# A decoder layer on one core: the scan's decay products, exponential and spreading one step ahead, and a fused state update

## The chip, the cores and the metric

The kernel runs on one core of a Trainium2 chip. Its engines work side by side, each through its own list of instructions in order, and wait for each other by semaphores: TensorE (PE in the profile; its weight loads are PEld), VectorE (DVE), ScalarE (ACT), GpSimd (POOL) and SyncE (SP), which only issues DMA here. The metric is the device time of one execution in microseconds; lower is better. Before the change it is the median of three runs.

## The reference

Two sequences of 1024 tokens of width 256 go through one decoder layer: a Mamba-2 mixer with a gated MLP, a cross attention over 77 context tokens, and a second gated MLP with integer weights, each with a residual and a layer norm. The part that the change touches is the state-space scan of the mixer, 8 heads of 64 columns, with a state of 128 rows for each head:

```python
def step(h, inputs):
    dA_t, dt_t, B_t, x_t, C_t = inputs
    dBx = jnp.einsum('bh,bn,bhp->bhpn', dt_t, B_t, x_t)
    h = h * dA_t[:, :, None, None] + dBx
    y = jnp.einsum('bhpn,bn->bhp', h, C_t)
    return (h, y)
```

After it, `y` gets a skip term `D * x`, is multiplied by `silu(z)`, normalised and projected from 512 to 256 columns.

## The kernel before

The 2048 tokens are 16 tiles of 128. The stages follow one another over the whole input: context keys and values, input projection with convolution, the scan, the first MLP, the queries, the attention over 16 tiles, the second MLP.

The scan is written in chunks of 128 tokens. A step n handles one chunk of one of the two sequences; the sequences take turns (b = 0 and 1), so there are 16 steps, and the state of one sequence is needed again two steps later. Steps 0 and 1 are written out; steps 2 to 15 are a loop of seven rounds of two steps each, on every engine (`steps`, L98 to L104). Step n does, besides small things:

- **Spreading** (POOL, `spread_decay`, L547): the log decays of the tile are copied (L551) and spread over a masked 128 x 2048 tile `a_upper` (L553), which lies in `parts`.
- **Decay products** (PE, L1514 to L1519): four matmuls of `later_high` with `a_upper` into PSUM banks 0 and 1.
- **Exponential** (ACT, L815) of these 1024 columns in place, and on DVE their product with the masked Gram matrix, the **mask** (L1133), which gives `decay`.
- **Inter product** (PE, L1525): `C` times the state before the chunk, two passes of 512 columns; it needs `cb_step`, which ACT copies (L813).
- **Intra products** (PE, L1539): eight heads, `decay` times `xdt`.
- **State**: POOL weighs `xdt` (L563), PE forms the gain (L1532, after the transposes), DVE adds it to the state (L1146) and multiplies the state with the tile's decay (L1149).
- **Finishing step n-1**: POOL adds the skip (L569) and DVE sums and gates (L1108, L1113); PE transposes the result (L1499), ACT copies it (L789) and squares it (L792), DVE splits off the low part (L1101), PE **projects** it (`project_gated`, 12 matmuls of 256 columns at L1382), and ACT copies the projection to `mixed` (L797).

All matmuls that go through a helper have line L1382, so that the operands tell them apart: `parts,later_high` are the decay products, `wout_high` and `wout_low` the projection, `work` with 512 columns the inter product and the gain.

The order on an engine is written out by hand. On PE a step is: decay products of n, inter product of n, transposes of n-1, gain of n-1, intra products of n, projection of n-1. On ACT: copy of `cb_step` for n, exponential of n, then `finish_step(n - 1)`, whose last instruction, the copy to `mixed`, waits for the projection of n-1. The next instruction on ACT is the copy of `cb_step` for n+1, and the inter product of n+1 waits for it (`pe.wait_ge(cb_copied, n + 1)`).

Of the kernel before, what the change touches and what calls it, by code (L numbers as in the profile page):

```python
# [97 lines left out]
def steps(engine, first, count, peeled=1, last=0):  # L98


    yield from range(first, first + peeled)
    with engine.Fori(first + peeled, count - last) as i:
        yield i
    yield from range(count - last, count)  # L104


def need(engine, semaphore, count):

    if not isinstance(count, int) or count > 0:
        engine.wait_ge(semaphore, count)  # L110
# [11 lines left out]
def decoder_program(nc, d):  # L122
# [8 lines left out]
    with ctx:  # L131
# [4 lines left out]
        def sem(name):  # L136
            return ctx.enter_context(nc.semaphore(name))
# [169 lines left out]
        def bank(k, n=512):  # L307
            return psum[:, 512 * k:512 * k + n]
# [27 lines left out]
        xdt_ready, xw_ready, xd_ready = sem("xdt_ready"), sem("xw_ready"), sem("xd_ready")  # L336
        inter_filled, intra_filled, gain_filled = sem("inter_filled"), sem("intra_filled"), sem("gain_filled")
        y_decayed, y_skipped, y_summed = sem("y_decayed"), sem("y_skipped"), sem("y_summed")
        state_decayed, state_ready = sem("state_decayed"), sem("state_ready")
        gated_ready, gated_squared = sem("gated_ready"), sem("gated_squared")  # L340
        wout_high_ready, wout_low_ready, gatedT_split = sem("wout_high_ready"), sem("wout_low_ready"), sem("gatedT_split")
        gatedT_filled, gatedT_ready = sem("gatedT_filled"), sem("gatedT_ready")
# [70 lines left out]
        def per_row(a, n):  # L413

            return a.unsqueeze(1).broadcast_to([P, n, a.shape[1]])

        def step_of(c, b):

            return BATCH * c + b, CHUNKS * b + c
# [56 lines left out]
        def _(pool):  # L476
# [96 lines left out]

            pool.wait_ge(conv_filled, CONV_TILES * BLOCKS)
            pool.wait_ge(z_filled, TILES)
            for c in steps(pool, 0, CHUNKS):
                for b in range(BATCH):
                    n, tile = step_of(c, b)
                    last = step_of(c, 0) if b else step_of(c - 1, BATCH - 1)
                    spread_decay(n, tile)  # L580
                    if isinstance(n, int) and n == 0:
                        pool.wait_ge(taps_done, PAIR_TAPS * PAIRED * BLOCKS)
                        pool.wait_ge(halo_done, 1 + PAIRED * (BLOCKS - 1))
                        pool.wait_ge(t_filled, 6 * BLOCKS)
                        nc.gpsimd.memset(state, 0.0).then_inc(state_zeroed, 1)
                        pool.wait_ge(t_drained, 5 * BLOCKS)
                    else:
                        weigh_state(n - 1, last[1])
                        add_skip(n - 1)
                        pool.wait_ge(y_skipped, n)  # L590
                    nc.gpsimd.tensor_tensor(xd, xtok[:, tile, :].rearrange("p (h e) -> p h e", h=SSM_HEADS), skip, ALU.mult) \
                        .then_inc(xd_ready, 1)

            first = slice(0, BLOCK_TILES)
            pool.wait_ge(gated_squared, step_of(BLOCK_TILES - 1, 0)[0] + 1)
# [78 lines left out]
        def _(act_e):  # L674
# [129 lines left out]
            act_e.wait_ge(taps_done, PAIR_TAPS * PAIRED * BLOCKS)  # L804
            act_e.wait_ge(halo_done, 1 + PAIRED * (BLOCKS - 1))
            act_e.wait_ge(t_filled, 6 * BLOCKS)
            for c in steps(act_e, 0, CHUNKS):
                for b in range(BATCH):
                    n, tile = step_of(c, b)
                    last = step_of(c, 0) if b else step_of(c - 1, BATCH - 1)  # L810

                    need(act_e, gain_filled, n - 1)
                    nc.scalar.copy(cb_step[:, b], cb[:, tile]).then_inc(cb_copied, 1)  # L813
                    act_e.wait_ge(decay_filled, n + 1)
                    nc.scalar.activation(decay_psum, decay_psum, ACT.Exp).then_inc(decay_ready, 1)  # L815
                    if not (isinstance(n, int) and n == 0):
                        finish_step(n - 1, last[1])

            def square_hs(i):

# [139 lines left out]
        def _(dve):  # L960
# [159 lines left out]
            for c in steps(dve, 0, CHUNKS):  # L1120
                for b in range(BATCH):
# [20 lines left out]
                    if not first:  # L1142

                        dve.wait_ge(gain_filled, n)
                        dve.wait_ge(state_decayed, n)
                        nc.vector.tensor_tensor(state[:, 1 - b], bank(5).rearrange("p (h e) -> p h e", e=HEAD_DIM),  # L1146
                                                state[:, 1 - b], ALU.add).then_inc(state_ready, 1)
                    need(dve, state_ready, n - 1)
                    nc.vector.tensor_tensor(state[:, b], state[:, b], per_head(edges[:, 1, tile, :], HEAD_DIM), ALU.mult) \  # L1149
                        .then_inc(state_decayed, 1)  # L1150

            def mixer_sum(i, between=None):

# [224 lines left out]
        def _(pe):  # L1378
# [127 lines left out]
                                              (wout_high[:, k, :], wout_low[:, k, :])) for k in range(INNER // P)]) \  # L1506
                    .then_inc(mixed_filled, 1)

            for c in steps(pe, 0, CHUNKS):
                for b in range(BATCH):  # L1510
                    n, tile = step_of(c, b)
                    first = isinstance(n, int) and n == 0

                    pe.wait_ge(a_upper_ready, n + 1)  # L1514
                    need(pe, mask_ready, n)
                    for h in range(2):
                        heads = slice(h * SSM_HEADS // 2, (h + 1) * SSM_HEADS // 2)
                        last = product(bank(h), [(later_high, a_upper[:, part, heads, :]) for part in range(2)])
                    last.then_inc(decay_filled, 1)  # L1519

                    pe.wait_ge(cb_copied, n + 1)
                    pe.wait_ge(state_zeroed, 1)
# [15 lines left out]
                    for h in range(SSM_HEADS):  # L1538
                        last = nc.tensor.matmul(bank(4)[:, h * HEAD_DIM:(h + 1) * HEAD_DIM], decay[:, h, :], xdt[:, h, :],  # L1539
                                                start=True, stop=True)  # L1540
                    last.then_inc(intra_filled, 1)
                    if not first:
                        project_gated(n - 1)
            transpose_gated(TILES - 1)
# [286 lines left out]
```

## Time and profile before

| what | value |
|---|---|
| median of 3 runs | 620.65 us (618.70 to 623.22) |
| the profiled execution | 618.48 us, of which the span from first to last instruction is 616.6 us |
| PE busy | 532.7 us (86% of the span) |
| PE weight loads | 453.2 us (73%) |
| DVE busy | 395.1 us (64%) |
| ACT busy | 268.0 us (43%) |
| POOL busy | 243.6 us (40%) |
| chain that ended last | PE 68%, DVE 14%, issue 5%, ACT 5%, POOL 5% |
| mean granted clock of TensorE | 0.951 |

Busy time is summed over one engine's instructions of all stages. The chain is followed back from the last instruction to whatever released each step, so that its shares say where the time went. In the timeline a row is a start, a duration, the engine, the line, the operation, the tile written and the tiles read; a bracket at its end gives the engine's idle time before it and what ended that.

### The profile page before, as it was taken

To read this page: it belongs to the slowest core of one execution; us is meant where nothing else is said; L and a number is where in the kernel's file an instruction comes from. 1 tells how busy PE (TensorE), PEld (TensorE's weight loads), DVE (VectorE), ACT (ScalarE), POOL (GpSimd) and SP (SyncE) were. 2 spreads that over 40 slices of the span, in tenths; PEclk is the share of its full clock that TensorE was granted. 3 is DMA by queue.
4 is the path that set the end of the run, shared out by engine and by line. 5 is a ranking of instruction groups with operands and counts; after the bars stand their busy time and mean duration, and the time that the engine had idled before them with its cause. 6 is when DMAs were issued, how large, how long until landed. Compare 5 with 4: busy or idle time off the path is not lost.

```text
span 616.6 us, 9058 instructions
## 1 busy us (share of the span) xinstructions
PE 532.7 (86%) x3220; PEld 453.2 (73%) x3220; DVE 395.1 (64%) x689; ACT 268.0 (43%) x517; POOL 243.6 (40%) x204
## 2 busy tenths in 40 slices
PE   1879897389999995979799976689999989999994
PEld 1668786357776774868687765589999968988884
DVE  1689877779999999445452416477787645456252
ACT  4477677434344437524231412355655524132230
POOL 2091100399888975345442713000070005343241
PEclk9989999599999996989899987899999989999998
DMA  8300002000000006000000000000000000010011
GB/s 293 58 2 2 0 1 95 0 2 1 0 0 0 0 0 238 1 1 0 2 0 1 0 1 0 1 2 1 2 2 1 1 0 1 2 35 35 1 35 35
DMA packets 11197, 13.08 MB, mean 21 GB/s; under 512 B 5402, under 2 KB 9754, under 8 KB 10778
## 3 DMA queue, kind: packets, MB, share of 16 engines
q1 hardware_dynamic: 11162, 12.62, 6.3%
q8 instruction: 22, 0.36, 0.2%
q14 instruction: 13, 0.11, 0.1%
HBM read 10.35 MB, written 2.26 MB: 20 GB/s over the span
## 4 chain that ended last, share of the span: by engine, by line
PE 68%; DVE 14%; issue 5%; ACT 5%; POOL 5%; DMA 1%; SPq 0%; DVEq 0%; ACTq 0%; POOLq 0%
PE psum L1382 50%; PE psum L1666 5%; DVE work L1045 5%; PE psum L1539 4%; POOL act_low L624 3%; PE psum L1653 2%; DMA wide<-in_ctx 1%; PE psum L1408 1%; DVE work L1133 1%; PE psum L1421 1%; ACT psum L815 1%; POOL keys_low L646 1%; PE psum L1553 1%; DVE late L1289 1%; DVE hT_low L993 1%
## 5 line engine op out<-in xcount | busy, mean ns | idle before, releaser
L624 POOL TENSOR_TENSOR act_low<-late,act_high 128x512 fp32r<-128x512 f32 (+1 forms) x48 | 69.3, 1447 | 41.2 <-ACT act_high L860 41.2
L852 ACT ACTIVATE late<-psum 128x512 f32<-128x512 f32 (+1 forms) x48 | 28.6, 597 | 124.4 <-PE psum L1382 124.4
L1219 DVE TENSOR_TENSOR late<-late,psum 128x512 f32<-128x512 f32 x44 | 30.0, 685 | 47.2 <-PE psum L1382 39.9
L1193 DVE TENSOR_TENSOR late<-psum,stream 128x256 f32<-128x256 f32 x32 | 13.4, 425 | 71.6 <-PE psum L1382 64.9
L1045 DVE SCALAR_TENSOR_TENSOR work<-work,vec 128x512 f32<-128x512 f32 x72 | 53.6, 814 | 0.0
L487 POOL TENSOR_SCALAR block_in_rstd<-cross_mean_var 128x4 f32<-128x4 f32 x4 | 0.8, 193 | 116.6 <-DVE cross_mean_var L1327 116.5
L1539 PEld LDWEIGHTS psum<-work 128*128 128x128 f32 x256 | 29.9, 192 | 14.2 <-DVE work L1133 14.2
L1382 PE MATMUL psum<-hT_high,ffn_gu_high 128*128 128x512 f32 x96 | 38.5, 401 | 0.5 <-DVE stream L1317 0.5
L1382 PE MATMUL psum<-mlp_down_high,act_high 128*128 128x256 f32 x96 | 31.6, 329 | 8.1 <-POOL act_low L624 8.1
L1382 PE MATMUL psum<-hT_high,ffn_gu_low 128*128 128x512 f32 x96 | 38.2, 398 | 0.0
L1382 PE MATMUL psum<-hT_low,ffn_gu_high 128*128 128x512 f32 x96 | 38.1, 397 | 0.0
L487 POOL TENSOR_SCALAR block_rstd<-block_mean_var 128x4 f32<-128x4 f32 x8 | 1.5, 192 | 92.5 <-DVE block_mean_var L1202 92.5
L1666 PEld LDWEIGHTS psum<-values,probT 128*128 128x128 f32 (+1 forms) x320 | 37.4, 192 | 0.8 <-ACT probT L922 0.8
L1666 PE MATMUL psum<-values,probT 128*128 128x51 f32 (+2 forms) x320 | 37.2, 273 | 0.5 <-ACT probT L922 0.5
L1382 PE MATMUL psum<-hT_high,mlp_gu_high 128*128 128x512 f32 x88 | 36.4, 414 | 1.4 <-DVE hT_low L993 1.4
L929 ACT ACTIVATE prob<-prob 128x616 f32<-128x616 f32 x32 | 23.0, 719 | 32.6 <-DVE prob L1293 32.6
L553 POOL TENSOR_SCALAR_AFFINE_SELECT parts<-work 128x2048 fp32r<-128x2048 f32 x16 | 36.2, 2265 | 2.1
L1382 PE MATMUL psum<-hT_low,mlp_gu_high 128*128 128x512 f32 x88 | 35.5, 404 | 0.0
L1382 PE MATMUL psum<-hT_high,mlp_gu_low 128*128 128x512 f32 x88 | 35.4, 402 | 0.0
L1382 PE MATMUL psum<-work 128*128 128x512 f32 x62 | 33.1, 615 | 2.3 <-ACT work L813 2.2
L1289 DVE TENSOR_REDUCE late<-psum 128x8 f32<-128x616 f32 x32 | 25.4, 793 | 14.7 <-PE psum L1382 14.7
L1539 PE MATMUL psum<-work 128*128 128x64 f32 x256 | 31.4, 276 | 2.6 <-DVE work L1133 1.7
(211 smaller groups left out, 1642.5 us busy)
## 6 DMA issues: line engine op xcount, KB each, us to landing
stream<-in_x SPq DMA_DIRECT2D x4, 512.0 KB, 10.0
out<-late SPq DMA_DIRECT2D x4, 512.0 KB, 2.9
ffn_gu<-in_ffn_gu SPq DMA_DIRECT2D x1, 1536.0 KB, 8.5
mlp_gu<-in_mlp_gu SPq DMA_DIRECT2D x1, 1408.0 KB, 6.1
wide<-in_win SPq DMA_DIRECT2D x1, 1288.0 KB, 8.6
mlp_down<-in_mlp_down SPq DMA_DIRECT2D x1, 768.0 KB, 4.4
ffn_down<-in_ffn_down SPq DMA_DIRECT2D x1, 768.0 KB, 9.9
wide<-in_wout SPq DMA_DIRECT2D x1, 512.0 KB, 8.8
```

The source lines that it names most:

```text
L553: nc.gpsimd.affine_select(out=a_upper.rearrange("p a h t -> p (a h) t"), in_=per_head(a_step.rearrange("p a h -> p (a h)"), P), compare_op ...
L624: nc.gpsimd.tensor_tensor(act_low[0:rows, m, :], act[0:rows, m % 2, :], act_high[0:rows, m, :].bitcast(f32), ALU.subtract).then_inc(p.act_ ...
L852: nc.scalar.activation(silu_gate[0:rows, m % 2, :], bank(2 + 2 * (m % 2))[0:rows], ACT.Silu) \
L929: nc.scalar.activation(prob[:, n % 2, heads, :], prob[:, n % 2, heads, :], ACT.Exp, scale=float(HD) ** -0.5) \
L1045: nc.vector.scalar_tensor_tensor(conv[:, m + u, :], raw[:, m + u, k:k + BLOCK], conv_w[:, conv_place[m + u], k:k + 1], conv[:, m + u, :], ...
L1193: nc.vector.tensor_tensor(summed[:, t, :], bank(down_bank(p, i, t), DIM), stream[:, BLOCK_TILES * i + t, :], ALU.add).then_inc(p.summed, 1)
L1219: nc.vector.tensor_tensor(act[:, m % 2, :], silu_gate[:, m % 2, :], bank(3 + 2 * (m % 2)), ALU.mult) \
L1289: nc.vector.tensor_reduce(top, scores, AX.X, ALU.max).then_inc(max_ready, 1)
L1382: last = nc.tensor.matmul(out, lhsT, rhs, start=k == 0, stop=k == len(pairs) - 1)
L1539: last = nc.tensor.matmul(bank(4)[:, h * HEAD_DIM:(h + 1) * HEAD_DIM], decay[:, h, :], xdt[:, h, :], start=True, stop=True)
L1653: last = nc.tensor.transpose(bank(4 + f % 2)[0:rows, k * P:(k + 1) * P], flat[:, begin:begin + rows], ident)
L1666: last = nc.tensor.matmul(bank(6)[:, at:at + count * VW], probT[0:rows, j, :], values[b][0:rows, j, 0:count, :].rearrange("p h e -> p (h e)"),
```

## The change

PE forms the decay products of step n+1 in step n, between the intra products of n and the projection of n-1 (`fill_decay`). ACT takes the exponential of n+1 inside `finish_step(n - 1)`, between the square and the copy to `mixed`. POOL's `spread_decay(n + 1)` stands at the end of round n in place of the start of round n+1. DVE updates the state with one `scalar_tensor_tensor` per head, state times the last tile's decay plus the gain, where it had one addition and one multiplication over all heads. The loop's last round is written out on POOL, ACT and PE.

```diff
@@ pool
-            for c in steps(pool, 0, CHUNKS):
+            spread_decay(0, 0)
+            for c in steps(pool, 0, CHUNKS, last=1):
...
-                    spread_decay(n, tile)
...
                     nc.gpsimd.tensor_tensor(xd, xtok[:, tile, :].rearrange("p (h e) -> p h e", h=SSM_HEADS), skip, ALU.mult) \
                         .then_inc(xd_ready, 1)
+                    if not last_step(n):
+                        spread_decay(n + 1, next_tile(c, b))
@@ scalar
+            def exponential(n):
+
+                act_e.wait_ge(decay_filled, n + 1)
+                nc.scalar.activation(decay_psum, decay_psum, ACT.Exp).then_inc(decay_ready, 1)
+
+            exponential(0)
+            for c in steps(act_e, 0, CHUNKS, last=1):
...
                     need(act_e, gain_filled, n - 1)
                     nc.scalar.copy(cb_step[:, b], cb[:, tile]).then_inc(cb_copied, 1)
-                    act_e.wait_ge(decay_filled, n + 1)
-                    nc.scalar.activation(decay_psum, decay_psum, ACT.Exp).then_inc(decay_ready, 1)
-                    if not (isinstance(n, int) and n == 0):
+                    if isinstance(n, int) and n == 0:
+                        exponential(1)
+                    elif last_step(n):
                         finish_step(n - 1, last[1])
+                    else:
+                        finish_step(n - 1, last[1], lambda: exponential(n + 1))
@@ vector
                         dve.wait_ge(gain_filled, n)
-                        dve.wait_ge(state_decayed, n)
-                        nc.vector.tensor_tensor(state[:, 1 - b], bank(5).rearrange("p (h e) -> p h e", e=HEAD_DIM),
-                                                state[:, 1 - b], ALU.add).then_inc(state_ready, 1)
-                    need(dve, state_ready, n - 1)
-                    nc.vector.tensor_tensor(state[:, b], state[:, b], per_head(edges[:, 1, tile, :], HEAD_DIM), ALU.mult) \
-                        .then_inc(state_decayed, 1)
+                        for h in range(SSM_HEADS):
+                            update = nc.vector.scalar_tensor_tensor(state[:, 1 - b, h, :], state[:, 1 - b, h, :],
+                                                                    edges[:, 1, last[1], h:h + 1],
+                                                                    bank(5)[:, h * HEAD_DIM:(h + 1) * HEAD_DIM],
+                                                                    ALU.mult, ALU.add)
+                        update.then_inc(state_ready, 1)
@@ tensor
-            for c in steps(pe, 0, CHUNKS):
+            def fill_decay(n):
+                pe.wait_ge(a_upper_ready, n + 1)
+                need(pe, mask_ready, n)
+                for h in range(2):
+                    heads = slice(h * SSM_HEADS // 2, (h + 1) * SSM_HEADS // 2)
+                    last = product(bank(h), [(later_high, a_upper[:, part, heads, :]) for part in range(2)])
+                last.then_inc(decay_filled, 1)
+
+            fill_decay(0)
+            for c in steps(pe, 0, CHUNKS, last=1):
...
-
-                    pe.wait_ge(a_upper_ready, n + 1)
-                    need(pe, mask_ready, n)
-                    for h in range(2):
-                        heads = slice(h * SSM_HEADS // 2, (h + 1) * SSM_HEADS // 2)
-                        last = product(bank(h), [(later_high, a_upper[:, part, heads, :]) for part in range(2)])
-                    last.then_inc(decay_filled, 1)
...
                     last.then_inc(intra_filled, 1)
+                    if not last_step(n):
+                        fill_decay(n + 1)
                     if not first:
                         project_gated(n - 1)
```

PE before, the second step of the loop's round, from the decay products to the first of the projection's 12 matmuls (L1514 is a register operation of a wait; the two rows of `psum<-work` with 512 columns are the inter product and the gain):

```order
L1514 REGISTER_ALU
L1382 MATMUL psum<-parts,later_high 128x512 x4
L1382 MATMUL psum<-work 128x512
L1499 MATMUL psum<-con,work 128x128 x4
L1382 MATMUL psum<-work 128x512
L1539 MATMUL psum<-work 128x64 x8
L1382 MATMUL psum<-wout_high,gatedT_high 128x256
```

The decay products stand behind the previous step's projection and ahead of the inter product. PE in the changed kernel, the same step (the helper's line is now L1400, the transposes L1517, the intra products L1559):

```order
L1400 MATMUL psum<-work 128x512
L1517 MATMUL psum<-con,work 128x128 x4
L1400 MATMUL psum<-work 128x512
L1559 MATMUL psum<-work 128x64 x8
L1528 REGISTER_ALU
L1400 MATMUL psum<-parts,later_high 128x512 x4
L1400 MATMUL psum<-wout_high,gatedT_high 128x256
```

The decay products now stand between the intra products and the projection, and the inter product follows the previous step's projection directly.

ACT before, from the copy of `cb_step` of one step to that of the next (ISA rows are register operations for the addresses):

```order
L813 COPY work<-wide 128x256
L814 REGISTER_ALU
L815 ACTIVATE psum<-psum 128x1024
L789 CAST gatedT_high<-psum 128x512
L792 ISA
L792 ACTIVATE psum,gated_ss<-work 128x512
L797 ISA
L797 COPY mixed<-psum 128x256
L813 ISA
L813 COPY work<-wide 128x256
```

The exponential L815 stands second. ACT in the changed kernel, the same stretch (L829 is the copy of `cb_step`, L820 the exponential, L807 the copy to `mixed`):

```order
L829 COPY work<-wide 128x256
L799 CAST gatedT_high<-psum 128x512
L802 ISA
L802 ACTIVATE psum,gated_ss<-work 128x512
L819 REGISTER_ALU
L820 ACTIVATE psum<-psum 128x1024
L807 ISA
L807 COPY mixed<-psum 128x256
L829 ISA
L829 COPY work<-wide 128x256
```

The exponential moved behind the square; the copy to `mixed` is still the last instruction ahead of the next step's copy of `cb_step`. POOL's list of instructions is the same but for the rounds of the loop that are written out.

## Rows read from the trace of the kernel before

**Rows 1.** The page's first line.

```profile
span 616.6 us, 9058 instructions
```

**Rows 2.** Windows, scan's loop: PE, PEld, DVE, ACT, POOL busy, clock, DMA.

```profile
140.00:196.00 56.00, 53.94 (x331) 40.40 (x330) 52.60 (x66) 23.24 (x48) 50.40 (x42) 1.00 0.00 0
```

**Rows 3.** Timeline of PE, one round of the loop (two steps).

```profile
164.46 1.10 PE L1382 MATMUL psum<-work 128*128 128x512 f32 x2 [0.35 <-ACT work L813]
...
166.69 1.90 PE L1539 MATMUL psum<-work 128*128 128x64 f32 x16
168.40 0.36 PE L1382 MATMUL psum<-wout_high,gatedT_high 128*128 128x256 f32 x1
...
169.78 0.28 PE L1382 MATMUL psum<-wout_high,gatedT_low 128*128 128x256 f32 x1
169.90 1.10 PE L1382 MATMUL psum<-parts,later_high 128*128 128x512 f32 x4
170.92 1.13 PE L1382 MATMUL psum<-work 128*128 128x512 f32 x2
...
173.49 2.00 PE L1539 MATMUL psum<-work 128*128 128x64 f32 x16
175.29 0.36 PE L1382 MATMUL psum<-wout_high,gatedT_high 128*128 128x256 f32 x1
...
176.65 0.28 PE L1382 MATMUL psum<-wout_high,gatedT_low 128*128 128x256 f32 x1
...
178.25 1.10 PE L1382 MATMUL psum<-work 128*128 128x512 f32 x2 [0.38 <-ACT work L813]
```

**Rows 4.** Timeline of ACT, the same round.

```profile
170.19 0.37 ACT L797 COPY mixed<-psum 128x256 f32 x1 [2.95 <-PE psum L1382]
170.46 0.41 ACT L813 COPY work<-wide 128x256 f32 x1
...
177.56 0.41 ACT L813 COPY work<-wide 128x256 f32 x1
```

**Rows 5.** Chain that ended last, the same round: start, duration, what.

```profile
171.03 1.02 ACT psum L815
...
172.20 1.24 DVE work L1133
```

**Rows 6.** Timeline of DVE, the same round.

```profile
174.54 0.68 DVE L1146 TENSOR_TENSOR work<-psum,work 128x512 f32<-128x512 f32 x1
175.14 1.56 DVE L1149 TENSOR_TENSOR work<-work 128x512 f32<-128x512 f32 x1
176.62 0.68 DVE L1108 TENSOR_TENSOR work<-psum,work 128x512 f32<-128x512 f32 x1
```

**Rows 7.** Timeline of POOL, the same round.

```profile
171.17 0.32 POOL L551 COPY work<-hs 128x16 f32 x1 [0.29 <-PE psum L1382]
...
178.05 0.34 POOL L551 COPY work<-hs 128x16 f32 x1 [0.44 <-PE psum L1382]
```

**Rows 8.** DVE groups by line and shape: count | busy us, mean ns.

```profile
L1149 DVE TENSOR_TENSOR work<-work 128x512 f32<-128x512 f32 x16 | 23.6, 1477 | 0.0
...
L1062 DVE TENSOR_TENSOR dt<-psum,vec 128x8 f32<-128x8 f32 x16 | 2.5, 166 | 9.3 <-ACT wide L732 9.1
...
L1016 DVE SCALAR_TENSOR_TENSOR work<-work 128x128 f32<-128x128 f32 x5 | 1.5, 293 | 0.2
```

**Rows 9.** Timeline of PE: intra products of steps 1 and 15, last transposes.

```profile
131.97 1.22 PE L1539 MATMUL psum<-work 128*128 128x64 f32 x9 [0.22 <-DVE work L1133]
...
228.51 2.00 PE L1539 MATMUL psum<-work 128*128 128x64 f32 x16
...
234.65 0.66 PE L1499 MATMUL psum<-con,work 128*128 128x128 f32 x4 [2.67 <-DVE work L1113]
```

**Rows 10.** Windows, columns as in rows 2, two stretches outside the scan.

```profile
390.00:408.00 18.00, 11.11 (x70) 9.34 (x68) 11.66 (x16) 9.10 (x14) 0.00 (x0) 1.00 0.00 1
...
269.00:273.00 4.00, 3.86 (x18) 3.52 (x18) 0.00 (x0) 0.00 (x0) 1.29 (x3) 0.59 0.00 0
```

More of the change, by code:

```diff
@@ L338, in decoder_program @@
         y_decayed, y_skipped, y_summed = sem("y_decayed"), sem("y_skipped"), sem("y_summed")
-        state_decayed, state_ready = sem("state_decayed"), sem("state_ready")
+        state_ready = sem("state_ready")
         gated_ready, gated_squared = sem("gated_ready"), sem("gated_squared")
@@ L415, in per_row, with last_step, next_tile @@
             return a.unsqueeze(1).broadcast_to([P, n, a.shape[1]])
+        def last_step(n):
+            return isinstance(n, int) and n == TILES - 1
+        def next_tile(c, b):
+            return step_of(c, 1)[1] if b == 0 else step_of(c + 1, 0)[1]
         def step_of(c, b):
@@ L806, in _ @@
             act_e.wait_ge(t_filled, 6 * BLOCKS)
-            for c in steps(act_e, 0, CHUNKS):
+            def exponential(n):
[3 more added lines that the diff above has]
+            for c in steps(act_e, 0, CHUNKS, last=1):
                 for b in range(BATCH):
```

## The prediction

> **What bounds the kernel now.** The change lies in the scan alone, so the page gives only the total, a span of 616.6 us [rows 1] in an execution of 618.48 us, and the stage has to be read. I read first the busy time by windows for the loop: over 56 us PE is busy 53.9, DVE 52.6, POOL 50.4, ACT 23.2, at full granted clock [rows 2]. Three engines are nearly full, so no single one can be relieved to much effect, and it matters how they are chained. ACT, the idle one, looks harmless; it is not.
>
> Next I read PE's timeline for one round of two steps [rows 3]. The inter products start at 164.46, 170.92 and 178.25, so a round takes 13.79 us and a step 6.89. The reader is to see how the two steps divide:
>
> - inter product to intra products: 2.23 in the first step, 2.57 in the second;
> - intra products to the projection's first matmul: 1.71 and 1.80;
> - projection, from its first start to the end of the last matmul (169.78 + 0.28 = 170.06, and 176.65 + 0.28 = 176.93): 1.66 and 1.64;
> - from that end to the next inter product: 0.86 and 1.32.
>
> Into that last gap fall the decay products, which start at 169.90 just as the projection runs out. But they are not what the inter product waits for: the row at 178.25 was idle for 0.38 and was released by ACT's L813. ACT's timeline says why [rows 4]. ACT stands idle for 2.95 us until the projection ends, then copies it to `mixed` (170.19), then copies `cb_step` (170.46, 0.41 long, so until 170.87), and at 170.92 the inter product starts. In the other half of the round L813 starts at 177.56 and ends at 177.97, ahead of 178.25. So a **handoff** PE, ACT, ACT, PE of 0.86 or 1.32 us closes every step, and the decay products are free, in its shadow.
>
> Third, the chain of waits: in the first half of the round it goes through this handoff, in the second through exponential (171.03, 1.02) and mask (172.20, 1.24) [rows 5]. The mask ends at 173.44 and the intra products start at 173.49, where 2.23 behind the inter product would be 173.15. The mask thus costs PE 0.34 once in a round, and nothing in the other step. That is all that an earlier exponential can give back.
>
> **The change, part by part.** *Decay products ahead of the projection.* The four matmuls of 512 columns stay, but their place is now ahead of the projection, and nothing is left on PE between the projection of n-1 and the inter product of n+1. The order on ACT has not loosened that: the copy to `mixed` still waits for the projection and still stands ahead of the copy of `cb_step`. So the handoff is laid bare and the decay products are added to PE's time. Their price: the projection's twelve matmuls of 256 columns start 1.38 / 11 = 0.125 apart, so four of twice the columns take about 1.0; the start at 169.90 followed by 170.92 says at most 1.02 [rows 3]. I take 1.0, with 0.94 and 1.1 as ends (0.94 allows for the slower first of the twelve; 1.1 is the whole row).
>
> *Exponential inside the finishing step.* It needs the decay products, which now end about 1.66 ahead of the projection's end, and takes 1.02 [rows 5]. So it is done before ACT can copy to `mixed`; it costs nothing, and if that cover failed it would add at most its overhang to the handoff. The mask for n+1 can start a good half step earlier, and the 0.34 a round, 0.17 a step, goes.
>
> *Spreading.* POOL's order of instructions does not change. From L551 to L551 is 6.88, with 0.44 idle at the end, so POOL needs 6.44 for a step [rows 7]; it stays below the new step.
>
> *State update.* What goes is the addition and the multiplication, from 174.54 to 176.62, 2.08 a step [rows 6]. What comes is eight fused operations on 64 columns. None stands in the trace; the nearest are 0.166 for 8 columns and 0.293 for 128 columns [rows 8], and I take 0.225 in proportion, so 1.8 for eight, between 1.3 and 2.4. DVE had 2.08 for this, and a longer step gives it 0.83 more (below), so eight operations may take 2.9, 0.36 each, before DVE matters. So this part is worth nothing on the path, either way.
>
> The removed multiplication is strange: 1.48 on average [rows 8], where the addition on as many columns takes 0.68 [rows 6]. The Trainium skill says (SBUF — State Buffer, Who interferes with whom) that a VectorE instruction with two SBUF inputs contends with a GpSimd instruction that reads SBUF, and one with a single SBUF input does not. The trace agrees: L1149 reads two SBUF tensors, L1146 one and PSUM. By this rule the fused operations, which read the gain from PSUM, would not be stretched, and 0.8 a step would be gained on DVE and by POOL; as DVE is covered, the sum would be the same.
>
> *The sum.* Per step 1.0 - 0.17 = 0.83, so 7.72 for 6.89. From the intra products of step 1 (131.97) to those of step 15 (228.51) the kernel runs 14 steps in 96.5 us, 6.90 each [rows 9], so the price holds for all of them: 14 x 0.83 = 11.6 us. Ahead of it, the exponential of step 1 now stands before the copy of `cb_step` of step 1, which can cost up to its 1.02 once; behind it, the way from the intra products of step 15 to the last transposes (6.14) runs over DVE, and 1.8 for 1.9 there changes nothing. I put head and tail at 0, at most 1 us. Against the profiled execution's 618.48 that makes 630.1. The runs' median, 620.65, is 2.2 above the profiled execution, so on the scale of the runs 632.3, and I give **632 us**.
>
> The bounds of this case: if the longer handoff, 1.32, comes down to 0.86 and the decay products cost 0.94, a step gains 0.54, 7.6 us in all; if the mask wait stays and they cost 1.1, it is 15.4. On the scale of the runs 628 to 636.
>
> **The rivals.**
>
> *A, the handoff gets hidden (other side: not slower).* Its place is between the projection and the next inter product. Without any handoff PE's own work in a round is 13.79 - 0.86 - 1.32 - 0.34 + 2.0 = 13.27, 6.64 a step, above POOL's 6.44. This would give 14 x 0.25 = 3.5 us back, 617 on the scale of the runs, within 1%. It decides from an exposed handoff under 0.25 us a step. For it speaks that ACT is busy only 23 of 56 us [rows 2]. Against it speaks the order of ACT, which lets no copy of `cb_step` pass the copy to `mixed`, and that the shortest handoff seen is 0.86. A result over 1% faster would need a step under 6.45, which PE's own work rules out unless it too shrinks.
>
> *B, DVE becomes the bound.* The eight pieces would need over 2.9 a step. At 0.45 each they take 3.6 and a step 8.4: 14 x 1.5 = 21 us, 642. Each has a scalar column whose address is computed in the loop, and 120 of them replace 31 instructions. Against it stand the two rows above, which put a piece near 0.2. The Trainium skill (VectorE: DVE Perf Modes, Rules for kernel authors) speaks against this edit: fusing chained operations brings little, since each instruction pays its pipeline flush, and one should keep the number of operations low. [...] In kind the trace agrees: 8 columns still take 0.166 [rows 8].
>
> *C, TensorE's clock falls.* In the loop it is 1.00 of 2.4 GHz [rows 2]. After the change PE would be idle for about 1.1 us in every step. After longer idle it does fall: 0.59 in 269 to 273 [rows 10]. Against it: from 390 to 408 PE works 11.1 of 18 us, in pieces, at 1.00 [rows 10]. At 1.2 GHz PE's 6.6 a step would at most double; for a third of the 14 steps that is some 30 us, 662.
>
> **How the numbers follow.** The forecast case, 628 to 636, gets 0.78; A gets 0.13, with what lies between it and the forecast; B 0.06, C 0.03. The single value is the forecast's. The range goes from **624 to 638**: it takes in the forecast's bounds and the part of A where only half of the handoff is hidden, and leaves out the rest of A, B and C, under 0.2. About 1%, 6 us, is what a measurement of this kernel tells from no change. Faster by more than that gets 0.05 (A with a shorter PE step as well), within it 0.13 (the rest of A, and the low end of the forecast with a cheaper tail), slower 0.82.
>
> **What the changed profile would show.** In PE's timeline the inter product of each step follows the previous projection, with an idle time near 1 us in its bracket, released by ACT's copy of `cb_step`, where it is 0.38 or nothing now; the intra products follow the inter product by 2.2 in both steps; a round takes about 15.4. In ACT's timeline the exponential ends before the copy to `mixed` starts. In DVE's groups the fused operation stands with 120 instructions near 0.2 us, and DVE's busy share in the loop falls. The prediction is wrong if a round is under 14.3 us, if PE's idle time ahead of the inter product is under 0.5, or if PE waits for DVE's state or mask instead.

## The result, and the profile after

The changed kernel has a median of 633.37 us over 4 runs (627.77 to 633.48), the kernel before, run beside it, 621.93 us over 4 (618.70 to 623.22). The ratio is 1.017, with a 95% interval of 1.0099 to 1.0241: slower, though the interval leaves open whether by as much as 2%. Three of its runs took 633.3 to 633.5 at a mean granted clock of 0.939 to 0.942, the fourth 627.77 at 0.952. The profiled execution is one of the three, with this span, where [rows 1] had 616.6:

```profile
span 631.6 us, 9219 instructions
```

Busy time by windows of the changed kernel, columns as in [rows 2]: two stretches at the scan's start, in which the clock is up and then down again, then the loop.

```profile
124.50:127.50 3.00, 1.59 (x8) 0.94 (x8) 1.65 (x2) 1.32 (x2) 2.93 (x3) 1.00 0.00 0
128.00:138.00 10.00, 8.59 (x25) 5.51 (x24) 4.68 (x8) 2.52 (x5) 4.59 (x5) 0.50 0.00 1
...
140.00:196.00 56.00, 47.72 (x296) 37.87 (x295) 44.27 (x102) 22.21 (x45) 45.97 (x39) 1.00 0.00 1
```

In the loop every engine is less busy than in [rows 2]: PE 47.7 for 53.9, DVE 44.3 for 52.6, POOL 46.0 for 50.4, ACT 22.2 for 23.2, at the same full clock. No engine has become the bound; the engines wait for each other. Where, PE's timeline of the changed kernel shows, columns as in [rows 3]: first the head (steps 0 and 1), then one round of the loop, then step 15.

```profile
122.37 2.05 PE L1400 MATMUL psum<-parts,later_high 128*128 128x512 f32 x4
125.91 1.13 PE L1400 MATMUL psum<-work 128*128 128x512 f32 x2 [1.49 <-ACT work L829]
126.88 2.85 PE L1559 MATMUL psum<-work 128*128 128x64 f32 x16
...
132.94 2.07 PE L1400 MATMUL psum<-work 128*128 128x512 f32 x2 [1.41 <-ACT work L829]
...
137.37 2.22 PE L1559 MATMUL psum<-work 128*128 128x64 f32 x16
...
165.45 1.13 PE L1400 MATMUL psum<-work 128*128 128x512 f32 x2 [0.86 <-ACT work L829]
...
167.71 1.90 PE L1559 MATMUL psum<-work 128*128 128x64 f32 x16
169.42 1.18 PE L1400 MATMUL psum<-parts,later_high 128*128 128x512 f32 x4
170.43 0.28 PE L1400 MATMUL psum<-wout_high,gatedT_high 128*128 128x256 f32 x1
...
171.73 0.28 PE L1400 MATMUL psum<-wout_high,gatedT_low 128*128 128x256 f32 x1
173.31 1.10 PE L1400 MATMUL psum<-work 128*128 128x512 f32 x2 [1.30 <-ACT work L829]
...
175.54 1.89 PE L1559 MATMUL psum<-work 128*128 128x64 f32 x16
177.24 1.19 PE L1400 MATMUL psum<-parts,later_high 128*128 128x512 f32 x4
...
179.56 0.28 PE L1400 MATMUL psum<-wout_high,gatedT_low 128*128 128x256 f32 x1
180.70 0.70 PE L1400 MATMUL psum<-work 128*128 128x512 f32 x1 [0.86 <-ACT work L829]
...
244.08 1.90 PE L1559 MATMUL psum<-work 128*128 128x64 f32 x16
...
249.94 0.66 PE L1517 MATMUL psum<-con,work 128*128 128x128 f32 x4 [2.53 <-DVE work L1131]
```

A round runs from 165.45 to 180.70, 15.25 us, where [rows 3] had 13.79. Between the projection's end (171.73 + 0.28 = 172.01) and the next inter product PE now does nothing for 1.30 us, and in the other half 0.86. In [rows 3] the decay products ran in these two gaps. Who ends the gap stands in ACT's timeline of the changed kernel, columns as in [rows 4]:

```profile
170.63 1.01 ACT L820 ACTIVATE psum<-psum 128x1024 f32<-128x1024 f32 x1 [2.37 <-PE psum L1400]
172.13 0.37 ACT L807 COPY mixed<-psum 128x256 f32 x1 [0.49 <-PE psum L1400]
172.66 0.40 ACT L829 COPY work<-wide 128x256 f32 x1 [0.16 <-issue]
```

The exponential is over at 171.64. ACT then waits 0.49 us for the projection, copies it to `mixed`, and copies `cb_step` until 173.06; at 173.31 the inter product starts. The chain that ended last says the same of this round (start, duration, what); exponential and mask, which stood in it in [rows 5], are gone:

```profile
172.13 0.05 ACT mixed L807
...
172.66 0.41 ACT work L829
173.07 0.23 issue
173.31 1.10 PE psum L1400 x2
```

The first decay products of the kernel before stand here:

```profile
121.71 1.76 PE L1382 MATMUL psum<-parts,later_high 128*128 128x512 f32 x4
```

By places, the 15.0 us between the two spans are: up to the first decay product 0.66 (122.37 for 121.71); from there to the intra products of step 1, the head, 15.00 for 10.26, so +4.74; the 14 steps to the intra products of step 15 106.71 (244.08 - 137.37) for 96.54, so +10.17; to the last transposes -0.28; the rest -0.29. The medians lie only 11.4 apart: the execution of before that was profiled was one of its quickest. So a part of the 15.0 is a difference between two executions and not between two kernels. This bears on the head's 4.74 above all, to which the experiments from the fourth on return.

### The profile page after: what moved, and what is told of

Same layout as the page of the kernel before. It is cut to its first block, busy times and chain, and to the rows that moved or that the text cites. A ratio compares the mean times of both kernels' runs of the same rounds, so it can differ in the third digit from the quotient of the medians.

```text
span 631.6 us, 9219 instructions
## 1 busy us (share of the span) xinstructions
PE 536.0 (85%) x3220; PEld 460.4 (73%) x3220; DVE 390.3 (62%) x778; ACT 268.3 (42%) x517; POOL 242.6 (38%) x204
## 3 DMA queue, kind: packets, MB, share of 16 engines
HBM read 10.35 MB, written 2.26 MB: 20 GB/s over the span
## 4 chain that ended last, share of the span: by engine, by line
PE 76%; DVE 9%; ACT 5%; issue 4%; POOL 4%; DMA 1%; SPq 0%; ACTq 0%; POOLq 0%; DVEq 0%
PE psum L1400 57%; PE psum L1688 5%; PE psum L1559 5%; POOL act_low L634 3%; PE psum L1675 2%; DVE work L1063 2%; PE psum L1439 2%; DMA wide<-in_ctx 1%; PE psum L1426 1%; PE psum L1517 1%; ACT work L829 1%; POOL keys_low L656 1%; PE psum L1575 1%; DVE late L1307 1%; DVE hT_low L1011 1%
## 5 line engine op out<-in xcount | busy, mean ns | idle before, releaser
L1400 PE MATMUL psum<-work 128*128 128x512 f32 x62 | 35.0, 648 | 17.1 <-ACT work L829 17.1
L1559 PEld LDWEIGHTS psum<-work 128*128 128x128 f32 x256 | 32.2, 198 | 9.2 <-issue 7.2
L1400 PE MATMUL psum<-hT_high,ffn_gu_high 128*128 128x512 f32 x96 | 38.4, 400 | 0.5 <-DVE stream L1335 0.5
L1400 PE MATMUL psum<-mlp_down_high,act_high 128*128 128x256 f32 x96 | 31.7, 330 | 8.1 <-POOL act_low L634 8.1
L1400 PE MATMUL psum<-hT_high,ffn_gu_low 128*128 128x512 f32 x96 | 38.2, 397 | 0.0
L1400 PE MATMUL psum<-hT_low,ffn_gu_high 128*128 128x512 f32 x96 | 38.1, 397 | 0.0
L1400 PE MATMUL psum<-hT_high,mlp_gu_high 128*128 128x512 f32 x88 | 36.5, 414 | 1.4 <-DVE hT_low L1011 1.4
L1400 PE MATMUL psum<-hT_low,mlp_gu_high 128*128 128x512 f32 x88 | 35.5, 403 | 0.0
L1400 PE MATMUL psum<-hT_high,mlp_gu_low 128*128 128x512 f32 x88 | 35.2, 400 | 0.0
L820 ACT ACTIVATE psum<-psum 128x1024 f32<-128x1024 f32 x16 | 16.1, 1008 | 41.5 <-PE psum L1400 41.5
```

The costliest lines, as they stand in the source:

```text
L1400: last = nc.tensor.matmul(out, lhsT, rhs, start=k == 0, stop=k == len(pairs) - 1)
```

## The experiments

Two theories stood first. H: the handoff over ACT, laid bare, costs the time. U: the eight fused operations cost it.

**One: the new order with the old state update** (`e1_pipe_only`). In the changed kernel:

```diff
-    for h in range(SSM_HEADS):
-        update = nc.vector.scalar_tensor_tensor(state[:, 1 - b, h, :], state[:, 1 - b, h, :],
...
-    update.then_inc(state_ready, 1)
+    dve.wait_ge(state_decayed, n)
+    nc.vector.tensor_tensor(state[:, 1 - b], bank(5).rearrange("p (h e) -> p h e", e=HEAD_DIM),
+                            state[:, 1 - b], ALU.add).then_inc(state_ready, 1)
+need(dve, state_ready, n - 1)
+nc.vector.tensor_tensor(state[:, b], state[:, b], per_head(edges[:, 1, tile, :], HEAD_DIM), ALU.mult) \
+    .then_inc(state_decayed, 1)
```

> The changed kernel with the old state update (one addition and one multiplication over all heads); everything one step ahead as in the change. Theory H (the handoff from the projection over two ACT copies to the next inter product is laid bare, since the decay products left its shadow): DVE is idle in every step of the changed kernel, so the old update fits; a round of two steps stays near 15.25 us and the total is 627 to 634. Rival U (the 120 small fused operations cost the time): a round falls back to about 13.8 and the total to 617 to 623.

Measured: 640.24 us (637.72 to 641.93, 4 runs) against 622.35 (19 runs), ratio 1.0293 (1.0236 to 1.0349). Neither theory had that: without the fused operations it is slower still. U falls, and H isn't all. The loop's two steps take 8.44 and 7.51 where the changed kernel has 7.80 and 7.42. DVE's timeline of this run, columns as in [rows 6]:

```profile
165.93 0.68 DVE L1147 TENSOR_TENSOR work<-wide,dt 128x512 f32 x1
...
170.78 1.46 DVE L1167 TENSOR_TENSOR work<-work 128x512 f32<-128x512 f32 x1
...
173.78 2.49 DVE L1147 TENSOR_TENSOR work<-wide,dt 128x512 f32 x1
176.20 1.21 DVE L1151 TENSOR_TENSOR work<-psum,wide 128x1024 f32<-128x1024 f32 x1
```

POOL's timeline of the same run:

```profile
173.42 2.31 POOL L561 TENSOR_SCALAR_AFFINE_SELECT parts<-work 128x2048 fp32r<-128x2048 f32 x1
```

And PE's:

```profile
177.46 2.00 PE L1559 MATMUL psum<-work 128*128 128x64 f32 x16 [0.52 <-DVE work L1151]
```

L1147 makes `xdt` from two SBUF tiles in 0.68 us. In every other step it takes 2.49: POOL's spreading had begun 0.36 us ahead of it (173.42) and ends at 175.73, and `xdt` ends just behind that, at 176.27. The mask, which is queued behind it on DVE, comes late, and PE waits 0.52 for it. In the changed kernel the order is the other way round. Here is its DVE timeline; the last row is of step 14, the written-out end of POOL's order:

```profile
168.88 1.61 DVE L1164 SCALAR_TENSOR_TENSOR work<-work,psum 128x64 f32<-128x64 f32 x8
...
172.12 0.69 DVE L1147 TENSOR_TENSOR work<-wide,dt 128x512 f32 x1
...
232.97 2.49 DVE L1147 TENSOR_TENSOR work<-wide,dt 128x512 f32 x1
```

And its POOL timeline, from the same two steps:

```profile
172.40 2.27 POOL L561 TENSOR_SCALAR_AFFINE_SELECT parts<-work 128x2048 fp32r<-128x2048 f32 x1
...
232.56 2.35 POOL L561 TENSOR_SCALAR_AFFINE_SELECT parts<-work 128x2048 fp32r<-128x2048 f32 x1
```

In the loop `xdt` starts 0.28 ahead of the spreading and takes 0.69; in step 14 it starts 0.41 behind it and takes 2.49, as in the experiment. The eight fused operations take 1.61 where the old update took 0.68 and 1.46, some 0.4 us more, and with the old update the spreading comes first in every other step. This gave theory L, called the lock below: POOL's spreading holds up a DVE operation with two SBUF inputs for its length, and whoever starts first is done first. The mask, which reads one input from PSUM, is not held: at 172.73 in the changed kernel it takes 1.21 beside the spreading, as it does at 176.20 in this run behind it. The Trainium skill (SBUF — State Buffer, Who interferes with whom) calls the ports that VectorE shares with GpSimd an exclusive lock, and says that a VectorE instruction with two SBUF inputs contends with a GpSimd instruction that reads SBUF; 2.49 for 0.68 agrees.

Against the changed kernel, which meets the lock in step 14 alone, it costs 14 x (7.91 - 7.62) = 4.1 us. The two spans lie 7.1 apart; 2.1 of the rest fall behind the last transposes, where the two kernels are the same.

**Two: the fused update alone, in the old order** (`e2_fused_only`): in the kernel before, the same lines the other way round.

> The kernel before with the fused state update alone; PE, ACT and POOL in the old order. H: the chain runs over PE and ACT, DVE's relief does not shorten it by more than the 0.34 us mask wait of a round; a round 13.4 to 13.8, total 615 to 622. U: a round near 15 and a total over 627.

Measured: 622.04 us (618.32 to 624.36, 10 runs) against 622.35 (19 runs), ratio 0.9992 (0.9963 to 1.0021); a step takes 6.87. By itself the fused update is worth nothing, as H says. Its worth in the changed kernel comes with the new order, where 0.4 us of DVE's time stand between `xdt` and the lock.

**Three: the handoff hidden** (`e3_copy_early`). ACT copies `cb_step` for n+1 inside `finish_step(n - 1)`, ahead of the exponential and of the copy to `mixed`, and for steps 0 and 1 ahead of their exponentials:

```diff
-    nc.scalar.copy(cb_step[:, b], cb[:, tile]).then_inc(cb_copied, 1)
...
+    def ahead():
+        copy_cb(n + 1, 1 - b, next_tile(c, b))
+        exponential(n + 1)
...
-    finish_step(n - 1, last[1], lambda: exponential(n + 1))
+    finish_step(n - 1, last[1], ahead)
```

> The changed kernel with one thing moved: ACT copies cb_step for step n+1 in the middle of the finishing step, ahead of the exponential, so that the inter product no longer waits for a copy that stands behind the copy to mixed; in steps 0 and 1 the copies stand ahead of the exponentials too. H: PE goes from the projection straight to the inter product, its idle time of 0.86 and 1.30 there goes, a round is about 13.2 (13.0 to 13.5) and the total 612 to 620. If PE's time comes from anything other than this handoff, a round stays near 15.2 and the total at 626 or more.

Measured: 619.31 us (617.54 to 623.78, 10 runs) against 622.35, ratio 0.9982 (0.9946 to 1.0018). That takes back all of the loss, and H stands: the only thing moved is the copy. (A part is the head's, 10.10 here for 15.00; the handoff's own part is the step in the loop, below.) PE's timeline, a row from the loop and one from step 14:

```profile
170.11 1.02 PE L1408 MATMUL psum<-work 128*128 128x512 f32 x2
...
219.88 2.97 PE L1567 MATMUL psum<-work 128*128 128x64 f32 x16 [1.85 <-DVE work L1159]
```

The inter product has no idle time ahead of it, and a step of the loop takes 6.53, less than before. But the last two steps take 8.34 and 9.55. DVE's timeline in step 14:

```profile
216.21 2.49 DVE L1155 TENSOR_TENSOR work<-wide,dt 128x512 f32 x1
```

POOL's at the same place:

```profile
215.81 2.35 POOL L561 TENSOR_SCALAR_AFFINE_SELECT parts<-work 128x2048 fp32r<-128x2048 f32 x1
```

And the window behind them, columns as in [rows 2]:

```profile
220.00:226.00 6.00, 6.00 (x28) 5.61 (x29) 4.67 (x14) 1.01 (x1) 3.95 (x4) 0.56 0.00 0
```

It is the lock again, in the step written out, and behind PE's 1.85 us of idling the granted clock is 0.56 on average, near the lower level of 1.2 GHz (0.50), where the loop had 1.00.

**Four: only the head's copies early** (`e4_head_copies`). In the changed kernel the exponentials of steps 0 and 1 stand ahead of the copies of `cb_step` for these steps, and PE is idle for 1.49 and 1.41 us there. Theory K: this idling keeps the clock low and makes the head's +4.74.

```diff
...
+    copy_cb(0, 0, 0)
     exponential(0)
...
+    if not (isinstance(n, int) and n <= 1):
+        copy_cb(n, b, tile)
     if isinstance(n, int) and n == 0:
+        copy_cb(1, 1, next_tile(c, b))
         exponential(1)
```

> The changed kernel with the copies of cb_step for steps 0 and 1 ahead of the exponentials of steps 0 and 1; from step 2 on unchanged. Theory K (the first steps are slow since PE waits there 1.5 and 1.4 us for these copies and its granted clock stays at the lower level until about 139 us): with the waits gone the clock rises some 10 us earlier, the intra products of step 1 start 4 to 6 us earlier, total 626 to 629.5, rounds of the loop stay at 15.25. Rival: the low clock there does not depend on these waits; then the gain is the exponential's 1 to 2 us and the total is 631 to 633.

Measured: 630.25 us (628.47 to 632.54, 4 runs) against 622.35, ratio 1.015 (1.0095 to 1.0204). PE's timeline of the head:

```profile
123.63 1.12 PE L1407 MATMUL psum<-work 128*128 128x512 f32 x2
...
131.61 2.00 PE L1566 MATMUL psum<-work 128*128 128x64 f32 x16 [0.21 <-DVE work L1158]
```

From the first decay product (121.79) to the intra products of step 1 it takes 9.82 where the changed kernel took 15.00; the clock is 1.00 from 124 on, and the loop's steps are unchanged (7.76 and 7.41). The median does not decide: K was expected at 626 to 629.5 and its rival at 631 to 633, and two runs are at 628.5 and 628.8, two at 631.7 and 632.5.

**Five: the old update again, with the lock taken away** (`e5_old_update_wait`). POOL spreads only when `xdt` of that step is written:

```diff
...
     if not last_step(n):
+        pool.wait_ge(xdt_ready, n + 1)
         spread_decay(n + 1, next_tile(c, b))
```

> The kernel of the run with the old state update and everything one step ahead, with one wait more: POOL starts the spreading for step n+1 only when DVE has formed xdt of step n. Theory L (in that kernel a round took 15.9, since DVE with the longer old update reached xdt, 0.68 long, only after POOL's spreading had started, and was then held for 2.49 until it ended): xdt is back at about 0.7 in every step and a round at 15.2 to 15.5. Rival: the old update itself is too long for DVE; then xdt's place does not matter and a round stays at 15.9.

Measured: 634.40 us in one run against 620.15 (13 runs). DVE's `xdt` is 0.68 in every step, and the loop is back at 15.2 a round (7.79 and 7.41), that of the changed kernel, though the update is the old one. L is confirmed in what it says of the order: what the fused update gives the changed kernel is `xdt`'s place ahead of the spreading. That a shared port is the reason is the rule of the Trainium skill cited above (SBUF — State Buffer, Who interferes with whom); the runs show the order of the starts and its price. The total stays near the changed kernel's although head and loop are shorter (10.72 for 15.00, and 7.54 a step for 7.62), since the scan begins 2.0 later and the stages behind the last transposes, the same in all kernels, take 385.8 for 381.7. DVE's timeline:

```profile
169.97 0.68 DVE L1148 TENSOR_TENSOR work<-wide,dt 128x512 f32 x1
```

POOL's behind it:

```profile
170.82 0.20 POOL L559 COPY work<-hs 128x16 f32 x1 [1.50 <-DVE work L1148]
171.16 2.00 POOL L561 TENSOR_SCALAR_AFFINE_SELECT parts<-work 128x2048 fp32r<-128x2048 f32 x1
```

POOL waits 1.50 us, and the steps are no longer for it; its spreading takes 2.00 undisturbed.

**Six: both mended** (`e6_copy_early_wait`): the early copy of the third experiment, and the wait of the fifth in step 14 alone.

```diff
...
+    if isinstance(n, int) and n == TILES - 2:
+        pool.wait_ge(xdt_ready, n + 1)
     spread_decay(n + 1, next_tile(c, b))
```

> The kernel with the early copy of cb_step, with the same wait in step 14 alone, where POOL's spreading for step 15 had held DVE's xdt for 2.49 us, PE had waited 1.85 and its granted clock had then fallen to the lower level. L: xdt of step 14 takes 0.7, the clock stays at 1.00 to the end of the scan, the last two steps take 6.6 each for 8.34 and 9.55, and the total is 613 to 617, 0.8 to 1.4% under the kernel before. Rival (the clock falls there for another reason): last steps stay above 8 and the total near 619.

Measured: 615.13 us (611.76 to 617.10, 8 runs) against 620.15 (617.80 to 623.71, 13 runs), ratio 0.9919 (0.9886 to 0.9952): under both kernels. The last two steps take 6.55 and 6.87. Its windows, the loop and the stretch in which the third experiment had the low clock:

```profile
140.00:196.00 56.00, 55.94 (x347) 43.37 (x347) 50.68 (x124) 24.18 (x50) 53.23 (x44) 1.00 0.00 0
...
220.00:226.00 6.00, 5.78 (x37) 4.13 (x36) 5.03 (x11) 2.59 (x5) 4.23 (x5) 1.00 0.01 3
```

And DVE's timeline in step 14:

```profile
215.60 0.68 DVE L1157 TENSOR_TENSOR work<-wide,dt 128x512 f32 x1
```

PE is busy for 55.94 of 56 us: now the loop is bound by PE. The one wait on POOL makes the last two steps 4.5 us shorter in the profiles (8.34 + 9.55 for 6.55 + 6.87). By the two ratios, 0.9982 and 0.9919, it is worth about 0.6%, some 4 us; the medians, 619.3 and 615.1, were taken beside different runs of before (622.35 and 620.15), and their gains over these differ by only 2.0.

**Seven: PE kept busy in the head** (`e7_filler`). Twelve transposes that nobody reads fill PE's idling ahead of the inter products of steps 0 and 1; ACT's order stays:

```diff
+    if isinstance(n, int) and n <= 1:
+        for k in range(12):
+            nc.tensor.transpose(bank(7)[:, (k % 4) * P:(k % 4 + 1) * P], ident, ident)
     pe.wait_ge(cb_copied, n + 1)
```

> The changed kernel with 12 transposes of the identity into an unused PSUM bank on PE ahead of the inter products of steps 0 and 1, where PE waits 1.5 and 1.4 us for the copy of cb_step; the order of ACT and all waits stay, the extra matmuls compute nothing that is used. K (the low clock in the first steps follows from that idling): the clock stays at the upper level from about 127 on, the intra products of step 1 start at 133 to 134 for 137.4, total 627 to 630. Rival: the clock falls all the same, and the extra work leaves the total at 633 to 635.

Measured: 631.00 us over 4 runs, ratio 1.0183 (1.0137 to 1.0230). In the profiled execution (628.59) the head is 10.66 long and the clock 1.00 from 124 on. PE's timeline:

```profile
123.46 1.47 PE L1543 MATMUL psum<-con 128*128 128x128 f32 x12
...
132.72 1.89 PE L1562 MATMUL psum<-work 128*128 128x64 f32 x16
```

The profile fits what K expected; the median, between K's 627 to 630 and the rival's 633 to 635, doesn't show it: two runs are at 628.6 and 629.3 with a mean clock of 0.952, two at 632.7 and 633.0 with 0.939.

**Eight: the handoff made longer** (`e8_copy_in_halves`). The copy of `cb_step` in two halves, each with its own start:

```diff
...
-    nc.scalar.copy(cb_step[:, b], cb[:, tile]).then_inc(cb_copied, 1)
+    nc.scalar.copy(cb_step[:, b, 0], cb[:, tile, 0]).then_inc(cb_copied, 1)
+    nc.scalar.copy(cb_step[:, b, 1], cb[:, tile, 1]).then_inc(cb_copied, 1)
...
```

> The changed kernel with ACT's copy of cb_step done as two copies of 128 columns, one after the other, for one of 256. H: the handoff lies bare on the path, so a step grows by just what the second copy adds, 0.2 to 0.3 us, a round from 15.25 to 15.65 to 15.85, the total by 3 to 4 us. If ACT had slack there, a round would stay at 15.25.

Measured: 632.22 us in one run. PE's timeline, a round:

```profile
169.82 1.10 PE L1401 MATMUL psum<-work 128*128 128x512 f32 x2 [1.54 <-ACT work L830]
...
177.26 1.13 PE L1401 MATMUL psum<-work 128*128 128x512 f32 x2 [0.94 <-ACT work L830]
```

ACT's timeline has the second half start 0.20 us behind the first, which takes 0.30, so the two halves overlap and cost less than expected: PE's idle time is 1.54 and 0.94 for 1.30 and 0.86, 0.24 and 0.08 more. The round is longer too, 15.5 for 15.25, which is what a handoff on the path must do. The total is no longer than the changed kernel's 633.37 because the head took 10.88 for 15.00.

**What the runs leave of K.** That the idling keeps the clock low doesn't fit the rows of the changed kernel. Its clock was at 0.50 up to the first idle time, at 1.00 from 124.5 to 127.5, and at 0.50 again from 128 to 138; the second idle time, 1.41 us ahead of 132.94, came when it had already fallen. What can be left of K is that the clock fell back soon after the first idle time.

The fifth and the eighth experiment have the head of the changed kernel, with the same idling (1.49 and 1.41; 1.58 and 1.50), and yet ran it at full clock, from 125.5 and 124 on: from the first decay product to the intra products of step 1 in 10.72 and 10.88, against 10.26 before. Four profiles thus have this idling, and the clock fell back in two of them, the changed kernel's and the first experiment's. In just these two, and in the third experiment, the decay products of step 0 took 2.05 us, all of them at the lower level (1.6 to 1.8 in the other profiles). The third, whose copies are early, goes from these decay products straight to the inter product, idles behind it (1.37, ahead of the intra products of step 0), and stayed at full clock from 125.5 on. The profiles of the fourth and the seventh experiment don't test K, since there the clock had risen within these decay products (1.77 and 1.56): without the idling such a head took 9.82 and 10.66, with it 10.72 and 10.88. So the rows say: where the clock is still low all through these decay products, the order of the changed kernel lost some 4 us in two executions of two (15.00 and 15.01, for 10.10 with the early copies of the third); where it rises earlier, in two of two, the head costs 0.5 to 0.6 more than before. That the first idle time brought the clock down is argued, not shown. How often an execution starts one way or the other, the runs don't settle: the kernels, the one before too, spread over mean clocks between 0.930 and 0.953, and no execution of before at the low end was profiled. A run's mean clock doesn't tell either. The second and the fifth experiment, profiled at 0.943 and 0.942, had the head at full clock and took 386.3 and 385.8 us behind the last transposes, where the same instructions took 382.0 in the profile of before.

## Why the prediction came out as it did

**The handoff: right.** It was forecast that PE would be idle for the 0.86 and 1.32 us read off [rows 3], released by ACT's copy of `cb_step`. It is 0.86 and 1.30. The third experiment hides it and has the whole loss back; the eighth lengthens it by 0.32 in a round, and a round grows by about 0.25.

**The price of a step: right in kind, a little too high.** Forecast 0.83, measured 0.73, so 10.2 us for 11.6 over 14 steps. The mis-sized term is that of PE's work: decay products and projection together were put at 1.0 + 1.66 and 1.0 + 1.64, and take 2.59 and 2.60, since the projection's first matmul, which took 0.36 in [rows 3], takes 0.28 behind the decay products. And the decay products follow the intra products by 1.71 and 1.70, where the projection followed by 1.71 and 1.80 in [rows 3].

**The mask's wait: right.** The intra products follow the inter product by 2.26 and 2.23, where 2.2 was forecast for both, and the exponential ends 0.49 us before ACT can go on to `mixed`.

**The state update: right on the sum, wrong in its reason.** Eight operations were put at 1.8 and take 1.61. DVE's group of the changed kernel (count | busy us, mean ns of one):

```profile
L1164 DVE SCALAR_TENSOR_TENSOR work<-work,psum 128x64 f32<-128x64 f32 x120 | 24.2, 273 | 0.0
```

One takes 273 ns, more than the 225 taken, but the next starts about 0.19 us after it. As forecast, they are not stretched beside POOL: the eight take 1.61 in every step of the loop. The step that failed is "So this part is worth nothing on the path, either way", with "eight operations may take 2.9, 0.36 each, before DVE matters". DVE's time was counted as a sum against the length of a step. But the two operations that it replaces, 2.0 us, already cost 0.29 a step in the new order (first experiment), because `xdt` then comes behind the start of POOL's spreading. With `xdt` only 0.28 ahead of the spreading, the update could last, as an estimate from these two rows, 1.61 + 0.28 = 1.9 before the spreading comes first, not 2.9. The rule of the Trainium skill on shared ports had been weighed for the removed multiplication; it wasn't applied to `xdt`, which also has two SBUF inputs and whose order against POOL the change moves. *Spreading* has the same gap: POOL, with 46 of 56 us busy, "stays below the new step", as forecast, but that settles the cost only for as long as DVE comes first, and in step 14 it did not (8.06 for 7.8).

**The head: wrong in the profiled execution.** "I put head and tail at 0, at most 1 us" was a count of exposed ACT time. At full clock that bound holds, 0.5 to 0.6. In the profiled execution it was 4.74: the exponential ahead of the copy leaves PE idle for 1.49 us, and behind that the clock fell back to its lower level until 138. Whether the idling brought it down stays open. Rival C looked for a falling clock in the loop, where PE is idle for about 1.1 us in every step and the clock stays at 1.00; it gave the head no thought.

**The total.** Against the medians, 11.4 us, the forecast of 11.6 is close, and partly by luck: the loop gives 10.2, and what lies on top is a difference of clocks that the prediction didn't have. Its step from the profiled execution to the runs, 2.2 us, is of that kind too.

**Rival A** was priced at 6.64 a step and 617, within 1%. With the handoff hidden a step takes 6.53 and the kernel 619.3, with the lock of step 14 mended 615.1 and a ratio of 0.9919. Its condition, that the handoff be hidden, isn't met by the change; its price was about right. **Rival B** didn't come: the eight pieces take 1.61, 0.20 each, where 0.36 was its limit.

## What to carry to other kernels

When work is moved out of a gap, ask what else filled the gap: a handoff over a second engine that was in its shadow must be moved ahead as well, and here one copy did it. Where one engine holds up another, compare the order of their starts, not only the sum of their busy time: here 0.4 us more on DVE cost it 1.8 in every other step. One wait that put the two in order, in a single step, gave back more time (4.5 us in the profiles) than the delayed operation takes (2.0).

## What was not expected of the hardware

- A VectorE product over 128x512 with both inputs in SBUF (`xdt`) takes 0.68 us alone and 2.49 if POOL's selection over 128x2048 started 0.36 to 0.41 us earlier. The other way round POOL loses little: 2.27 for 2.00.
- Eight independent operations on 128x64 overlap: 273 ns each, 1.61 us for eight.
- Idle times of 0.86 to 1.54 us in every step left the granted clock at 1.00 through the whole loop (changed kernel and eighth experiment). At the scan's start, with an idle time of 1.49 us just behind decay products that had run at the lower level, the clock of the changed kernel was up from 124.5 to 127.5 and at 0.50 from 128 to 138.
